# Cross-attention, key stage in instructions of two PSUM banks, with six key-part buffers and the first row of maxima inside the stage

**Profiler page.** The page is one execution under the profiler, slowest core; times in us unless marked ns, Lnnn a source line. Parts: engine busy times, 40 slices in busy tenths (PEclk is TensorE's granted clock), DMA queues, the critical chain, the costliest instruction groups (busy, mean ns, idle before and its releaser), DMA issues.

```text
span 367.7 us, 6859 instructions; the slowest of 8 cores (360.1 to 367.7 us)
## 1 busy us (share of the span) xinstructions
PE 305.3 (83%) x2536; PEld 183.5 (50%) x2536; DVE 298.5 (81%) x493; ACT 228.4 (62%) x410; POOL 201.4 (55%) x182
## 2 busy tenths in 40 slices
PE   1469896889797499998969879879977897999994
PEld 1366453444442136555546546546644564666772
DVE  3478896687999848999967998997898899688654
ACT  5057744444642159896569768657967774758764
POOL 2019995577796534464535645444644555498740
PEclk9869997999999769999999989999999999999999
DMA  6993588996685765096120019612001600000000
GB/s 178 249 281 101 134 152 180 306 249 171 161 231 160 179 163 140 2 241 161 45 55 5 3 29 232 142 44 61 3 2 38 192 2 1 4 2 2 2 2 7
DMA packets 26513, 39.61 MB, mean 108 GB/s; under 512 B 7312, under 2 KB 18320, under 8 KB 26416
## 3 DMA queue, kind: packets, MB, share of 16 engines
q1 hardware_dynamic: 26480, 39.18, 41.8%
HBM read 28.79 MB, written 5.15 MB: 92 GB/s over the span
## 4 chain that ended last, share of the span: by engine, by line
DVE 28%; PE 19%; issue 7%; ACT 6%; DMA 4%; SPq 0%; DVEq 0%; ACTq 0%
DVE best L342 9%; DVE prob_lo L1241 8%; PE s_ps L1083 4%; PE o_ps L1101 4%; PE s_ps L1090 4%; DMA table_words<-bias_scr 4%; DVE s_ps L1234 3%; ACT prob L1182 3%; DVE near_sum L327 2%; PE o_ps L1103 2%; PE a_ps L281 2%; ACT seen_words L314 2%; DVE tops L331 2%; DVE best L353 2%; PE a_ps L1120 1%
## 5 line engine op out<-in xcount | busy, mean ns | idle before, releaser
L1325 POOL TENSOR_TENSOR prob_lo<-prob 128x512 bf16<-128x512 f32 x101 | 117.1, 1161 | 106.5 <-ACT prob L1182 106.3
L1182 ACT ACTIVATE prob<-s_ps 128x512 f32<-128x512 f32 x204 | 122.8, 617 | 55.6 <-PE s_ps L1090 34.7
L1241 DVE TENSOR_TENSOR prob_lo<-prob 128x512 bf16<-128x512 f32 x103 | 85.8, 838 | 24.0 <-ACT prob L1182 23.5
L1101 PE MATMUL o_ps<-values,prob 128*128 128x129 f16 x816 | 98.3, 221 | 4.7 <-DVE prob_lo L1241 3.8
L1103 PE MATMUL o_ps<-values,prob_lo 128*128 128x65 f16 x816 | 92.9, 193 | 0.0
L1101 PEld LDWEIGHTS o_ps<-values,prob 128*128 128x128 bf16 x816 | 75.6, 98 | 32.4 <-DVE prob_lo L1241 7.9
L281 PE MATMUL a_ps<-k_slot,q_seek 128*128 128x512 f16 (+1 forms) x208 | 74.6, 386 | 17.2 <-DVE tops L331 6.9
L1083 PE MATMUL s_ps<-q_hihi,k_slot 128*128 128x512 f16 x204 | 79.0, 388 | 7.3 <-ACT prob L1182 4.7
L1103 PEld LDWEIGHTS o_ps<-values,prob_lo 128*128 128x128 bf16 x816 | 73.6, 98 | 22.2 <-issue 0.5
L1090 PE MATMUL s_ps<-q_low,k_slot 128*128 128x512 f16 x204 | 78.5, 387 | 0.3 <-ACT q_low L295 0.3
L314 ACT ACTIVATE seen_words<-a_ps 128x512 bf16<-128x512 f32 x90 | 55.9, 645 | 0.9 <-DVE best L342 0.4
(11 more groups left out here) (127 smaller groups left out, 300.3 us busy)
## 6 DMA issues: line engine op xcount, KB each, us to landing
table_words<-bias_scr SPq DMA_DIRECT2D x16, 512.0 KB, 8.3
tab<-in_cs_k SPq DMA_DIRECT2D x13, 512.0 KB, 7.1
ctxT<-in_ctxT SPq DMA_DIRECT2D x6, 512.0 KB, 9.1
k_slot<-k_scr SPq DMA_DIRECT2D x24, 128.0 KB, 3.6
k_slot<-k_scr SPq DMA_DIRECT2D x12, 256.0 KB, 8.4
k_scr<-k_slot SPq DMA_DIRECT2D x8, 256.0 KB, 4.1
table_words<-in_wq SPq DMA_DIRECT2D x2, 512.0 KB, 13.2
k_slot<-k_slot SPq DMA_DIRECT2D x8, 128.0 KB, 3.0
```

Source lines behind the costliest of these rows:

```text
L1101: pe.matmul(acc, prob_hi[:, n % P_BUFS, rows, 1], values[:, t, u, :], start=(place == 0 and r % 2 == 0), stop=False, skip_group_check=True)
L1182: act.activation(prob[:, n % P_BUFS, :], s_ps[:, n % S_BUFS, :], ACT.Exp, scale=1.0 / SCALE).then_inc(s_exp, 1)
L1241: dve.tensor_tensor(prob_lo[:, n % P_BUFS, :], prob[:, n % P_BUFS, :], prob_hi[:, n % P_BUFS, :, 1], ALU.subtract).then_inc(s_lo, 1)
L1325: pool.tensor_tensor(prob_lo[:, n % P_BUFS, :], prob[:, n % P_BUFS, :], prob_hi[:, n % P_BUFS, :, 1], ALU.subtract).then_inc(s_plo, 1)
```

**Old kernel.**

- time, median of 3 runs: 371.91 us (370.51 to 373.79)
- time of the profiled execution: 369.48 us
- its span, slowest core (core 2): 367.7 us (cores: 360.1 to 367.7)
- mean granted TensorE clock, core 2: 0.957
- TensorE busy, share of the span: 305.3 us, 83%
- VectorE busy: 298.5 us, 81%
- ScalarE busy: 228.4 us, 62%
- GpSimd busy: 201.4 us, 55%
- DMA: 39.61 MB, mean 108 GB/s

**Reference program.**

```python
# x (1,1024,128), ctx (1,6404,128), mask (1,6404), H=16 heads, HKV=4, D=64, GROUPS=H//HKV=4
h = layernorm(x)
Q = (h @ Wq) as 16 heads of 64;  K = (ctx @ Wk), V = (ctx @ Wv) as 4 heads of 64
Q, K = rope(Q), rope(K)                       # x * cos + half-swapped x * sin
scores = Q @ K.T * D ** -0.5 + rel_pos_bias[:, clip(|i - j|, 0, 383)]
scores = where(mask, scores, -1e9)
out = softmax(scores) @ V                     # 4 query heads share one K and V head
x = x + out @ Wo
y = layernorm(x)
return x + tanh(y @ W @ A1 @ A2 + ffn_bias)
```

**Change tried.**

- Key products: VectorE handles both products of an item in one instruction over two PSUM banks, where it had two instructions. The term buffers move out of the second key slot, two of them into the buffers `best` and `seen_words`.
- Search of key head 0: pieces go in pairs of two heads of one chunk, 26 pairs, into two banks. One reduction takes a pair, except in the two chunks near the diagonal, where each piece still has an instruction of its own. Pairs up to 18 share one buffer of two banks; later ones alternate between two.
- Values: 13 items of a chunk (four tiles, two banks) in place of 26 of two tiles, with one buffer of two banks after the first two items.
- The last search pairs come earlier in the loop, which is 27 iterations long, not 29. In an iteration the search pair is ahead of the values on TensorE; VectorE takes a value item one iteration after its projection.
- Two sums of terms that VectorE did go to GpSimd.
- Six key-part buffers, not three, and four semaphores for the stores of the high part, not two.
- The row of maxima of key head 0 (`after_search`, `turn_row`, `take_row`) stands at the end of the key stage and no longer at the start of the second block.
- All eight PSUM banks are one tensor that both blocks cut up.

```diff
--- before
+++ after
 KST = 4
-PARTS = 3
+PARTS = 6
+HIGHS = 4
 STEPS = GROUPS * TILES
...
-SPAN = SEEK_LAG + ITEMS
-EARLY_VALUES = 4
-RING_VALUES = 2 * EARLY_VALUES
+SPAN = ITEMS + 1
 TABS = 3
...
+PAIRS = SEEKS // 2
+LAST_VALUES_PAIR = 18
+
+def ring(u, i):
+
+    return (i - SEEKS) if u == 0 else (u - 1) * (SEEKS + 1) + i + 1
+
+
+def sought(u, i):
+
+    return PAIRS + 1 + ring(u, i)
+
+
+def pair_item(p):
+    return SEEK_LAG + p if p < 20 else {20: 23, 21: 23, 22: 24, 23: 25, 24: 25, 25: 26}[p]
...
+
+
+def pair_taken(p):
+    return sum(2 if near_chunk(q * 2 // REP) else 1 for q in range(p + 1))
...
-        self.last_parts = sb("last_parts", [P, 2, CHUNK], F16)
-        self.a_ps = ctx.enter_context(nc.psum_tensor("a_ps", [P, A_BUFS, 512], F32))
+        self.banks = ctx.enter_context(nc.psum_tensor("banks", [P, 8, 512], F32))
+        self.a_ps = self.banks[:, 0:A_BUFS, :]
...
-        k_sin = sb("k_sin", [P, KST, CHUNK], F32)
+        k_terms = sb("k_terms", [P, KST - 2, 2, CHUNK], F32)
...
-        staging = shared.k[1][:, 0, :].bitcast(F32)
-        k_rot = staging[:, 0:KST * CHUNK].rearrange("p (s n) -> p s n", s=KST)
-        parts = [shared.k[1][:, 0, 2 * (KST + i) * CHUNK:2 * (KST + i + 1) * CHUNK].rearrange("p (a n) -> p a n", a=2)
-                 for i in range(PARTS - 1)] + [shared.last_parts]
+        best = shared.best[:, :, :].rearrange("p r n -> p (r n)").bitcast(F32)
+        terms = [k_terms[:, 0, :, :], k_terms[:, 1, :, :], best.rearrange("p (i n) -> p i n", i=2),
+                 shared.seen_words[:, 0:2 * CHUNK].rearrange("p (i n) -> p i n", i=2)]
+        parts = [shared.k[1][:, 0, 2 * i * CHUNK:2 * (i + 1) * CHUNK].rearrange("p (a n) -> p a n", a=2)
+                 for i in range(PARTS)]
...
-        k_ps = ps("k_ps", [P, 2, 2, 512])
-        v_ps = ps("v_ps", [P, 512])
+        seek_ps, v_ps = shared.banks[:, 0:2, :], shared.banks[:, 2:4, :]
+        k_ps = shared.banks[:, 4:8, :].rearrange("p (s i) n -> p s i n", i=2)
+        spare_ps = shared.banks[:, 1, :]
...
-        s_high = [sem("p_high0"), sem("p_high1")]
+        s_high = [sem(f"p_high{i}") for i in range(HIGHS)]
...
-        def summed_by_vector(n):
-            return n in (ITEMS - 5, ITEMS - 3)
-
-        def rotated(eng, n):
-            by_vector = sum(summed_by_vector(m) for m in range(n + 1))
-            if summed_by_vector(n):
-                eng.wait_ge(s_rot_late, by_vector)
+        def pairs_at(n):
+            return [p for p in range(PAIRS) if pair_item(p) == n]
+
+        def pair_bank(p):
+            first = 2 * (p % 2) if p > LAST_VALUES_PAIR else 0
+            return shared.banks[:, first:first + 2, :]
+
+        def wait_pair(pe, p):
+            if p == LAST_VALUES_PAIR + 1:
+                pe.wait_ge(s_vl, CHUNKS)
             else:
-                eng.wait_ge(s_rot, n + 1 - by_vector)
-
...
+        def tiles_of(c):
+            return range(c * CHUNK // P, (c * CHUNK + width(c)) // P)
 
...
         def values_at(n):
...
+            return {0: [2], 1: [3]}.get(n, [(n + 5) // 2] if n % 2 == 1 and (n + 5) // 2 < CHUNKS else [])
...
+        def value_bank(c):
+            return seek_ps if c == 1 else v_ps
...
+            def project_tile(c, t):
+                k = t % (CHUNK // P)
+                return pe.matmul(value_bank(c)[:, k // 2, k % 2 * GROUPS * D:(k % 2 + 1) * GROUPS * D],
+                                 ctxT[:, t * P:(t + 1) * P], wv[:, :], start=True, stop=True)
+
+            def project_values(c):
+                after(pe, s_vl, c)
+                for t in tiles_of(c):
+                    mm = project_tile(c, t)
                 mm.then_inc(s_v, 1)
+
+            def seek_pair(p):
+                wait_pair(pe, p)
+                for k in range(2):
+                    c, r = PIECES[0][2 * p + k]
+                    w = width(c)
+                    mm = pe.matmul(pair_bank(p)[:, k, 0:w], shared.q_seek[:, 0, r * P:(r + 1) * P],
+                                   shared.k[0][:, 1, c * CHUNK:c * CHUNK + w], start=True, stop=True)
+                mm.then_inc(shared.s_seek, 1)
...
-            for v in range(EARLY_VALUES - 1):
-                pe.wait_ge(s_ctx[v * 2 * P // LOAD], 16)
-                project_values(v)
+            pe.wait_ge(s_ctx[0], 16)
+            project_values(0)
+            for t in (4, 5):
+                project_tile(1, t)
...
-            project_values(EARLY_VALUES - 1)
+            project_tile(1, 6)
+            project_tile(1, 7).then_inc(s_v, 1)
             for n in range(SPAN):
                 if n < 2:
                     pe.wait_ge(s_qterms, 2 * (n + 1))
                 if n < ITEMS:
                     project_keys(n)
-                for v in values_at(n):
-                    project_values(v)
-                for i in pieces_at(n):
-                    if i == 0:
+                for p in pairs_at(n):
+                    if p == 0:
                         pe.wait_ge(s_q_seek, 32)
                         pe.wait_ge(s_const, 1)
-                        pe.wait_ge(s_vl, RING_VALUES - 1)
-                    if i % REP == 0:
-                        high_out(pe, i // REP)
-                        pe.wait_ge(s_spare, i // REP + 1)
-                    shared.seek(pe, 0, i)
+                        pe.wait_ge(s_vl, 2)
+                    if p % 2 == 0:
+                        high_out(pe, p // 2)
+                        pe.wait_ge(s_spare, p // 2 + 1)
+                    seek_pair(p)
+                for c in values_at(n):
+                    project_values(c)
+            shared.turn_row(pe, 0)
...
-            def value_low(v):
-                dve.wait_ge(s_vh, v + 1)
-                dve.scalar_tensor_tensor(out=value_part(v, 0), in0=value_psum(v), scalar=v_scale[:, :],
-                                         in1=value_part(v, D), op0=ALU.mult, op1=ALU.subtract).then_inc(s_vl, 1)
+            def value_low(c):
+                dve.wait_ge(s_vh, c + 1)
+                dve.scalar_tensor_tensor(out=value_part(c, 0), in0=value_psum(c), scalar=v_scale[:, :],
+                                         in1=value_part(c, D), op0=ALU.mult, op1=ALU.subtract).then_inc(s_vl, 1)
+
+            def take_pair(p):
+                dve.wait_ge(shared.s_seek, p + 1)
+                c, r = PIECES[0][2 * p]
+                w = width(c)
+                if near_chunk(c):
+                    for k in range(2):
+                        dve.wait_ge(shared.s_table[r + k], 16)
+                        after(dve, shared.s_taken, pair_taken(p) - 2)
+                        dve.tensor_tensor_reduce(shared.near_sum[:, k, :], pair_bank(p)[:, k, :],
+                                                 shared.table[:, r + k, (c - NEAR_AT) * CHUNK:(c - NEAR_AT + 1) * CHUNK],
+                                                 1.0, LEAST, ALU.add, ALU.max, shared.tops[:, 0, r + k, c:c + 1]
+                                                 ).then_inc(shared.s_taken, 1)
+                else:
+                    dve.tensor_reduce(shared.tops[:, 0, r:r + 2, c], pair_bank(p)[:, :, 0:w], AX.X, ALU.max
+                                      ).then_inc(shared.s_taken, 1)
...
-                dve.scalar_tensor_tensor(out=k_rot[:, n % KST, 0:w], in0=k_ps[:, n % 2, 0, 0:w], scalar=k_scale[:, :],
-                                         in1=tab[:, c % TABS, 0, 0:w], op0=ALU.mult, op1=ALU.mult)
-                dve.scalar_tensor_tensor(out=k_sin[:, n % KST, 0:w], in0=k_ps[:, n % 2, 1, 0:w], scalar=k_scale[:, :],
-                                         in1=tab[:, c % TABS, 1, 0:w], op0=ALU.mult, op1=ALU.mult).then_inc(s_terms, 1)
-                if summed_by_vector(n):
-                    dve.wait_ge(s_terms, n + 1)
-                    dve.tensor_tensor(k_rot[:, n % KST, 0:w], k_rot[:, n % KST, 0:w], k_sin[:, n % KST, 0:w], ALU.add
-                                      ).then_inc(s_rot_late, 1)
+                if n == 3:
+                    dve.wait_ge(s_bias_out, 16)
+                dve.scalar_tensor_tensor(out=terms[n % KST][:, :, 0:w], in0=k_ps[:, n % 2, :, 0:w], scalar=k_scale[:, :],
+                                         in1=tab[:, c % TABS, :, 0:w], op0=ALU.mult, op1=ALU.mult).then_inc(s_terms, 1)
...
-            for v in range(EARLY_VALUES):
-                value_low(v)
+            for c in range(2):
+                value_low(c)
             for n in range(SPAN):
                 if n < ITEMS:
                     key_terms(n)
-                for v in values_at(n):
-                    value_low(v)
-                for i in pieces_at(n):
-                    shared.take(dve, 0, i)
+                if n >= 1:
+                    for c in values_at(n - 1):
+                        value_low(c)
+                for p in pairs_at(n):
+                    take_pair(p)
+            shared.after_search(dve, 0)
...
             def key_high(n):
-                rotated(act, n)
+                act.wait_ge(s_rot, n + 1)
                 if n >= PARTS:
```

(79 more changed lines are left out.)

34 lines of the change are left out of this document (16 added, 18 removed).

**Estimate beforehand.** VectorE was taken to bound the key stage's second half. Gains of 8 us (VectorE), 1 us (part buffers) and 1 us (row of maxima), less 4 us, made 6 us: 371.9 to 366.0 us, range 361.0 to 371.5.

**After the run.** The edit cost 1.2% of the run time.

The changed kernel takes 374.45 us (median, 372.3 to 377.1) beside 370.84 us for the kernel before on the same chip: ratio 1.0118, 95% interval 1.0099 to 1.0137. It is slower by 1.2%; the forecast was 366 us.

A forecast was written before the change was run, and what follows sets the result against it.

The forecast's parts named there:

- VectorE's work: Key stage: 61 instructions fewer at about 0.1 us each, 6 us; with the two sums, 8 us leave VectorE.
- The path: Key stage: the net gain of 6 us, after 4 us taken off, lies all on the path.
- The way to the other side: Key stage: TensorE waits for VectorE at each of 26 items, 0.4 us each, clock adds more: 374 us; slower 0.10.
- The row of maxima: Before the key stage's end, it frees the first low scores, which waited until 130.79 us: 1 us.
- Two sums for GpSimd: Key stage: GpSimd gets both sums (2 x 1.27 us), 6.0 us for two items, 78 us for 26.
- Six part buffers: Between 50 and 70 us, ScalarE's 7.5 us wait for part-buffer stores goes; 1 us of it counted.

**Why the prediction was wrong.**

The main cause: in the changed key stage TensorE and VectorE are tied in a closed loop. Search pairs and value chunks each have one PSUM buffer of two banks, and on TensorE the pair, which waits for VectorE to read the pair before, stands ahead of a value chunk of 1.72 us and of the key products of 1.72 us, for which VectorE then waits. Two items took 7.82 us, though VectorE had 5.9 us of work. With value items of two tiles, each bank for itself, and with the values ahead of the pair, two items took 5.96 us and the kernel 0.9867 of the time before (0.9800 to 0.9933), with all other parts of the change left in; as changed it took 1.0118 (1.0099 to 1.0137). (A turn of two items is the time from VectorE's terms of one key item to those of the next but one; a pair is two search pieces, a take VectorE's maximum over them, and a key item the work on one chunk for one pair of key heads.)

Point by point:

- *VectorE's work: right.* The prediction took 8 us off VectorE: 6 us for the fixed part of 61 merged instructions and 2 us for the two sums. Its busy time fell by 9.0 us, from 298.5 to 289.5. The single prices differ a little. Two 512-wide key products took 1.32 us from start to start of what follows (95.19 to 96.51 us in the trace before), the merged one 1.20 us (106.93 to 108.13 after): 0.12 saved. Two value instructions took 1.32 us, the merged one 1.19 us (108.13 to 109.32): 0.13. Two reductions took 1.19 us (97.17 to 98.36), the merged one 1.13 us (101.50 to 102.63): 0.06 and not 0.1. Over all 61 that is 6.1 us, as predicted. The Trainium skill, page "Perfetto Trace Analysis", section "Optimizing Scalar/DVE Operations", gives about 125 ns for VectorE's data access on PSUM; the key products and values agree with it (0.12 and 0.13 us), the reductions save half as much.
- *The path: wrong, and this is the step that failed.* The prediction counted VectorE's freed time as gained, "all on the path", and took off 4 us in all, which it did not work out, for the closer tie of TensorE and VectorE and for GpSimd. It came to a gain of 6 us; measured was a loss of 3.6 us (374.45 beside 370.84 us). The bound it used for what comes after was a sum of work per engine (about 6.0 us for two items on each of GpSimd and VectorE). But what set the pace here was a closed chain of instructions and buffer waits: release of the pair buffer, pair, values, key products, terms, value item, take, release. That chain was 0.23 + 0.43 + 1.72 + 1.72 + 0.20 + 1.20 + 1.19 + 1.14 = 7.83 us, as the trace shows (7.82), and most of it could have been added up ahead of the run: the order of calls is in the diff, and the trace before has about 0.9 us for two tiles of values and 1.8 us for key products on TensorE. Putting the values ahead of the pair on TensorE, with nothing else changed, brought the kernel from 1.0118 to 0.9991 (0.9958 to 1.0023), and the second half of the stage from 44.5 to 39.9 us.
- *The way to the other side was named and thought unlikely.* The prediction's strongest case against it, at 374 us, was that TensorE waits for VectorE at each item because pairs and values have one two-bank buffer each, for 0.4 us an item, made worse by the clock. That tie is what happened, but the price was another: TensorE waited 1.64 us for every second pair, about 0.8 us an item, and the slowest core's mean granted clock was 0.961, not lower than before (0.957). So that 374 us lies beside the measured 374.45 is in part luck. The chance of 0.10 for this way was not worked out from any row.
- *The middle of the stage: the freed time is not gained there even without the loop, and the prediction did not see it.* It named the DMA share of 0.92 and 0.80 between 50 and 70 us only as a reason to count little for the part buffers. In the kernel before, every wait of VectorE of 1 us or more ahead of a key item between 50 and 92 us ends within 0.13 us of the landing of a load of rotary tables, on all eight cores. With both edits (two-tile value items, values ahead of the pair) it is the same, and from the third to the thirteenth key item it took about 41.4 us, beside 41.0 before, although VectorE had less to do. Only the second half was shorter, 37.4 us beside 41.6. In the changed kernel itself these waits are few, because the loop holds that part too, at nearly the same pace (37.9 us).
- *Both buffers make a loop.* Moving VectorE's take ahead of its value item, which shortens the loop over the pair buffer by 1.19 us, left the kernel at 1.0114 (1.0060 to 1.0168): TensorE's values then waited for the value item instead, and two items took 7.42 us. Values ahead of the pair without smaller items left a loop of 6.72 us through the value buffer. Smaller value items with the pair still ahead gave 6.43 us and 0.9976 (0.9928 to 1.0023). The order has a price by itself: in the kernel before, with search pieces put ahead of values, two items took 6.86 us where they had taken 6.34 (ratio 1.0052, 0.9989 to 1.0115).
- *A larger block on TensorE is not free even where it saves VectorE work.* A chunk of values on TensorE is one block of 1.72 us in front of what VectorE needs next; two items of 0.86 us in two single banks carry the same work in smaller steps. Which of the two helps more, the smaller item or its second bank, no run separates. The same page and section of the Trainium skill, "Optimizing Scalar/DVE Operations" in "Perfetto Trace Analysis", says: "If Scalar/Vector aren't saturated, but are causing bubbles on other engines, breaking up instructions may allow work to be completed sooner." The runs with two-tile value items agree with it: they have more VectorE instructions than the changed kernel and are 1.4% and 2.5% faster (0.9976 and 0.9867 against 1.0118).
- *The row of maxima: right.* 1 us was predicted. From the first score matmul to the first exponential the time fell from 2.76 to 1.90 us, by 0.86 us, on every core.
- *Two sums for GpSimd: no cost shown.* GpSimd was named as a limit of 6.0 us for two items. In the changed kernel it was busy at most 7.96 of 10 us between 80 and 120 us, and with two-tile value items and the values ahead of the pair two items took 5.96 us with both sums still on GpSimd.
- *The start of the stage: a loss that was not predicted, and that hardly counts.* Before, four single banks carried the first value items ahead; after, the third key-term item started 11.0 us after the first, not 7.0. With one more value chunk in the idle pair banks it started at 7.3 us, and the stage up to the first score became at most 0.6 us shorter (99.3 from 99.9 us). In all variants the thirteenth item starts 48 to 52 us after the first, in the median, whatever the start was.
- *Six part buffers: the wait is gone, a gain is not shown.* The prediction counted 1 us. Before, ScalarE waited 7.5 us for the stores of a part buffer between 30 and 95 us on core 2; in the changed kernel no core has such a wait there. As the loop or the table loads held that part of the stage, what this is worth is open; no run puts the three buffers back.

The time difference is a little larger than the stage shows in one trace: the edit of the order made the stage 2.6 us shorter (97.3 from 99.9 us) and the ratio smaller by 0.0127, which is 4.7 us. The intervals of the two ratios allow about 3.3 to 6.1 us. With both edits the kernel is 4.9 us faster than the kernel before (2.5 to 7.4), of which the trace shows 1.2 us in the stage and 0.9 us at the row of maxima. One execution's trace is a rough measure here, as its cores differ by up to 8 us in the stage, and the second block is not equal from one execution to another; the rest is not assigned.

**What to carry to other kernels.**

When a change replaces several small buffers by one large one, write down the closed chain before the sum of work: from the release of the buffer through every instruction that stands behind that wait, on all engines, back to the release. If it is longer than the busiest engine's work for the same items, the freed work is lost as waits. Look also at what holds each part of the stage: where a transfer does, time freed on an engine is not gained. On an in-order engine, put what waits for a reader last and what a reader waits for first, and merge only instructions whose block does not stand in front of something that another engine is about to need.

**What the hardware showed that was not expected.**

In the changed kernel the granted TensorE clock dropped on four of the eight cores at the start of the stage, where the kernel before had it full on all of them. On core 3 TensorE idled 1.65 us before a value chunk at 33.97 us and 2.57 us before the next at 40.25 us; between 42 and 44 us the granted clock was 0.50, and the matmuls of the second chunk took 3.41 us, not 1.99 us:

```profile
33.97 1.99 PE L656 MATMUL banks<-wv,ctxT 128*128 128x256 f32 x8 [1.65 <-DVE values L805]
...
40.25 3.41 PE L656 MATMUL banks<-wv,ctxT 128*128 128x256 f32 x8 [2.57 <-DVE values L805]
...
42.00:44.00 2.00, 2.00 (x5) 1.44 (x5) 0.00 (x0) 0.30 (x1) 0.00 (x0) 0.50 0.04 8
```

That is the lower of the clock's two levels, 1.2 GHz where 2.4 is full. On these four cores the wait was so paid a second time: the third key item came 11.9 us after the first, and 10.2 us on the four cores that kept the full clock. All eight had idled 2.57 us before that chunk; the four on which the clock fell had idled 1.22 to 1.65 us before the chunk ahead of it, the other four 0.48 to 0.73 us. The Trainium skill, page "TensorE: Matmul & The Clock Gate", section "Part 1: The HAM clock gate", gives the same two levels and names idling as what leads to the lower. The trace agrees on the levels (0.50 and 1.00); on idling it agrees in part, as four cores with the same 2.57 us kept the full clock.

Later the order is the other way round. Between 50 and 90 us the changed kernel had the full clock on all eight cores. In the kernel before it was 0.50 on core 2 between 60 and 64 us, after TensorE had idled 3.34 us up to 60.55 us.
